# The products of the attention in plain float32 in place of three products of halves

**Profiler page.** The page is one execution under the profiler, slowest core; times in us unless marked ns, Lnnn a source line. Parts: engine busy times, 40 slices in busy tenths (PEclk is TensorE's granted clock), DMA queues, the critical chain, the costliest instruction groups (busy, mean ns, idle before and its releaser), DMA issues.

```text
span 249.0 us, 4807 instructions
## 1 busy us (share of the span) xinstructions
PE 241.9 (97%) x1594; PEld 217.8 (87%) x1594; DVE 169.3 (68%) x376; ACT 126.8 (51%) x226; POOL 117.1 (47%) x132
## 2 busy tenths in 40 slices
PE   7899989999999999999999999999999999999994
PEld 6789877899888988899888988899888998899884
DVE  3689997677684966777684966767684974457353
ACT  2576476645437534645446534546356444644460
POOL 2622794673067704574067613475057622565250
PEclk9999999999999999999999999999999999999999
DMA  7963450000200010000200001000200002000202
GB/s 224 345 200 106 149 170 1 1 3 1 84 3 0 1 65 21 0 0 0 84 0 0 0 33 51 0 0 0 84 0 0 0 3 81 0 3 0 84 3 84
DMA packets 11307, 11.75 MB, mean 47 GB/s; under 512 B 416, under 2 KB 11040, under 8 KB 11296
## 3 DMA queue, kind: packets, MB, share of 16 engines
q1 hardware_dynamic: 10480, 10.81, 13.5%
q10 hardware_dynamic: 816, 0.79, 0.9%
HBM read 7.41 MB, written 4.19 MB: 47 GB/s over the span
## 4 chain that ended last, share of the span: by engine, by line
PE 89%; DVE 4%; DMA 2%; ACT 1%; issue 1%; POOL 1%; SPq 0%; POOLq 0%
PE up L364 33%; PE a_bank L294 33%; PE d_bank L387 16%; PE a_bank L285 4%; DMA wat<-in_L_attn_w_attn_dram 2%; PE d_bank L410 2%; DVE z_lo L687 1%; DVE above L778 1%; DVE below L778 1%; ACT x2T_hi L523 1%; POOL rstd L859 1%; DVE x2T_lo L687 1%; ACT w12T L576 0%; PE up L285 0%; PE d_bank L402 0%
## 5 line engine op out<-in xcount | busy, mean ns | idle before, releaser
L874 POOL TENSOR_TENSOR hid_lo<-hid,hid_hi 128x512 fp32r<-128x512 f32 x39 | 50.9, 1305 | 95.0 <-ACT hid_hi L562 95.0
L364 PE MATMUL up<-x2T_hi,w12T 128*128 128x512 f32 x176 | 69.7, 396 | 0.8 <-ACT w12T L576 0.6
L364 PE MATMUL up<-x2T_lo,w12T 128*128 128x512 f32 x176 | 69.6, 396 | 0.0
L739 DVE TENSOR_TENSOR hid<-up,gate 128x512 f32<-128x512 f32 (+1 forms) x48 | 33.0, 687 | 45.7 <-ACT gate L553 45.4
L562 ACT ACTIVATE hid_hi<-hid 128x512 fp32r<-128x512 f32 x40 | 25.2, 630 | 31.5 <-DVE hid L739 31.5
L387 PE MATMUL d_bank<-w3T,hid_hi 128*128 128x256 f32 x160 | 40.7, 291 | 0.0
L364 PEld LDWEIGHTS up<-x2T_hi,w12T 128*128 128x128 f32 x176 | 33.1, 188 | 8.0 <-ACT w12T L576 0.8
L364 PEld LDWEIGHTS up<-x2T_lo,w12T 128*128 128x128 f32 x176 | 33.0, 188 | 7.0
L387 PE MATMUL d_bank<-w3T,hid_lo 128*128 128x256 f32 x160 | 39.1, 281 | 0.0
L553 ACT ACTIVATE gate<-up 128x512 f32<-128x512 f32 x40 | 23.5, 587 | 19.7 <-PE up L364 19.6
L681 DVE TENSOR_SCALAR xn<-xs,mv,rstd 128x256 f32 (+1 forms) x64 | 29.2, 507 | 2.1 <-POOL rstd L859 1.3
(11 more groups left out here) (126 smaller groups left out, 513.9 us busy)
## 6 DMA issues: line engine op xcount, KB each, us to landing
xs<-in_L_attn_x_dram SPq DMA_DIRECT2D x7, 512.0 KB, 4.2
out_dram<-xs SPq DMA_DIRECT2D x7, 512.0 KB, 2.9
w_n<-in_L_ffn_w_dram SPq DMA_DIRECT2D x2, 640.0 KB, 5.9
w_n<-in_L_ffn_w_dram SPq DMA_DIRECT2D x1, 704.0 KB, 8.1
wat<-in_L_attn_w_attn_dram SPq DMA_DIRECT2D x1, 512.0 KB, 5.7
out_dram<-xs SPq DMA_DIRECT2D x2, 256.0 KB, 2.2
xs<-in_L_attn_x_dram ACTq DMA_DIRECT2D x1, 256.0 KB, 3.6
xs<-in_L_attn_x_dram SPq DMA_DIRECT2D x1, 256.0 KB, 3.2
```

The source lines that it names most:

```text
L364: last = pe.matmul(up_bank[n % 2][g][:, :], w12T[:, k, c, :], part[:, k, :], start=(at == 0), stop=(at == 2 * KD - 1))
L739: dve.tensor_tensor(hid[rows, n % 2, :], up_bank[n % 2][1 if n < HC else 0][rows, :], gate[rows, n % 2, :], ALU.mult).then_inc(hid_ready, 1)
L874: pool.tensor_tensor(o, i, h.bitcast(F32), ALU.subtract).then_inc(hid_lo_ready, 1)
```

**Old kernel.**

- time, median of 3 runs: 252.26 us (250.58 to 252.41)
- span of the profiled execution: 249.0 us
- TensorE matmul busy: 241.9 us (97%)
- TensorE weight load busy: 217.8 us (87%)
- VectorE busy: 169.3 us (68%)
- ScalarE busy: 126.8 us (51%)
- GpSimd busy: 117.1 us (47%)
- mean granted TensorE clock: 1.000

**Task.**

```python
def attn(x, w_attn, w_o):                     # W = 128
    q, k, v = split(x @ w_attn.T, 3)
    q = q / W
    # windows of 128 queries; keys of the window before and of its own
    sim = einsum('bwie,bwje->bwij', bq, bk2)
    sim = where(keep, sim, 0.0)
    attn = square(relu(sim))
    out = einsum('bwij,bwje->bwie', attn, bv2)
    return out @ w_o.T

def ffn(x, w1, w2, w3):                       # quantize: -1, 0 or 1 by the mean of abs(w)
    hidden = sigmoid(x @ quantize(w1).T) * (x @ quantize(w2).T)
    return hidden @ quantize(w3).T

x = x + attn(layernorm(x), w_attn, w_o)       # x: (8, 512, 256) float32
x = x + ffn(layernorm(x), w1, w2, w3)
```

**Modification.** All operands of the attention's products are kept once, in plain float32. `three` becomes `product`, one matmul for each pair of operands. VectorE copies each filled attention bank to SBUF (`keep`), and ScalarE's `_hi` drains and GpSimd's `at_low` go away; the two composed weights are copied by ScalarE alone. The feed-forward part and its halves (`x2T_hi`, `x2T_lo`, `hid_hi`, `hid_lo`) stay, and so does the order of TensorE's program.

```diff
-        m_hi, m_lo = sb("m_hi", [P, KD, D], F32R), sb("m_lo", [P, KD, D], F32R)
-        wvo_hi, wvo_lo = sb("wvo_hi", [P, KD, D], F32R), sb("wvo_lo", [P, KD, D], F32R)
+        mT, wvo = sb("mT", [P, KD, D]), sb("wvo", [P, KD, D])
...
-            def three(out_ap, terms):
-
-                n = len(terms) * 3
-                at = 0
-                for lh, ll, rh, rl in terms:
-                    for l, r in ((lh, rh), (lh, rl), (ll, rh)):
-                        last = pe.matmul(out_ap, l, r, start=(at == 0), stop=(at == n - 1))
-                        at += 1
+            def product(out_ap, terms):
+
+                for at_, (l, r) in enumerate(terms):
+                    last = pe.matmul(out_ap, l, r, start=(at_ == 0), stop=(at_ == len(terms) - 1))
                 return last
...
-                    three(bk[:, :], [(m_hi[:, k, ms], m_lo[:, k, ms], x_hi[:, k, :], x_lo[:, k, :])
-                                     for k in range(KD)]).then_inc(a_full, 1)
+                    product(bk[:, :], [(mT[:, k, m * P:(m + 1) * P], xt[:, k, :]) for k in range(KD)]).then_inc(a_full, 1)
...
-                        last = three(bk[:, (j % 2) * D:(j % 2 + 1) * D],
-                                     [(x_hi[:, k, js], x_lo[:, k, js], wvo_hi[:, k, :], wvo_lo[:, k, :])
-                                      for k in range(KD)])
+                        last = product(bk[:, (j % 2) * D:(j % 2 + 1) * D],
+                                       [(xt[:, k, j * P:(j + 1) * P], wvo[:, k, :]) for k in range(KD)])
...
-                        last = three(bk[:, c0:c0 + 2 * P],
-                                     [(x_hi[:, k, js], x_lo[:, k, js], z_hi[:, k, qs], z_lo[:, k, qs])
-                                      for k in range(KD)])
+                        last = product(bk[:, c0:c0 + 2 * P],
+                                       [(xt[:, k, j * P:(j + 1) * P], z[:, k, q0:q0 + 2 * P]) for k in range(KD)])
...
-                            terms.append((at_hi[:, g, c:c + P], at_lo[:, g, c:c + P], u_hi[:, j, :], u_lo[:, j, :]))
-                        last = three(bk[:, (i % 2) * D:(i % 2 + 1) * D], terms)
+                            terms.append((at[:, g, c:c + P], u[:, j, :]))
+                        last = product(bk[:, (i % 2) * D:(i % 2 + 1) * D], terms)
...
-                act.activation(sc_sq[:, h, cols], sc_pos[:, h, cols], ACT.Square, scale=1.0 / WINDOW).then_inc(sq_ready, 1)
-                act.activation(at_hi[:, h, cols], sc_pos[:, h, cols], ACT.Square, scale=1.0 / WINDOW).then_inc(at_hi_ready, 1)
+                act.activation(at[:, h, cols], sc_pos[:, h, cols], ACT.Square, scale=1.0 / WINDOW).then_inc(at_ready, 1)
...
-            def low(b, stage, h, hi, dst):
-
-                dve.wait_ge(a_hi, highs_of(b, stage, B - 1) + h + 1)
-                dve.tensor_tensor(dst, bank_of(b, stage, h)[:, :], hi.bitcast(F32), ALU.subtract).then_inc(a_drained, 1)
+            def keep(b, stage, h, dst):
+
+                dve.wait_ge(a_full, turn_of(b, stage, B - 1) + h + 1)
+                dve.tensor_copy(dst, bank_of(b, stage, h)[:, :]).then_inc(a_drained, 1)
...
-            dve.tensor_tensor(m_lo[:, :, :].rearrange("p k d -> p (k d)"), d_bank[0][:, :],
-                              m_hi[:, :, :].rearrange("p k d -> p (k d)").bitcast(F32), ALU.subtract).then_inc(comp_done, 1)
...
-                hid_low(f, 1)
-                hid_low(f, 2)
-                at_low(a)
-                hid_low(f, 3)
-                hid_low(f, 4)
+                for n in (1, 2, 3, 4):
+                    hid_low(f, n)
```

More of the change, by code:

```diff
@@ L43 @@
                (0, X2T): 16}
-FIRST_HIGHS = {(0, XT): 0, (0, ZT): 2, (0, UV): 4, (1, XT): 6, (1, ZT): 8, (1, UV): 10, (0, X2T): 12}
 def turn_of(b, stage, last):
@@ L55, in turn_of @@
     return b * A_USES + 2 + 2 * stage
[L58 to L66, removed]
 def build(nc, x, w_attn, w_o, w1, w2, w3, out):
@@ L124, in build @@
         xn1, xn2 = sb("xn1", [P, NB, D]), sb("xn2", [P, NB, D])
-        xT_hi, xT_lo = sb("xT_hi", [P, KD, T], F32R), sb("xT_lo", [P, KD, T], F32R)
+        xT, xT_first = sb("xT", [P, KD, T]), sb("xT_first", [P, KD, T])
         x2T_hi, x2T_lo = sb("x2T_hi", [P, KD, T], F32R), sb("x2T_lo", [P, KD, T], F32R)
-        z_hi, z_lo = sb("z_hi", [P, KD, T], F32R), sb("z_lo", [P, KD, T], F32R)
-        u_hi, u_lo = sb("u_hi", [P, NB, D], F32R), sb("u_lo", [P, NB, D], F32R)
+        z = sb("z", [P, KD, T])
+        u = sb("u", [P, NB, D])
         sc_pos = sb("sc_pos", [P, 2, 512])
-        sc_sq = sb("sc_sq", [P, 2, 512])
-        at_hi, at_lo = sb("at_hi", [P, 2, 512], F32R), sb("at_lo", [P, 2, 512], F32R)
+        at = sb("at", [P, 2, 512])
         gate = sb("gate", [P, 2, T])
@@ L148, in build @@
         comp_full = sem("comp_full")
-        comp_hi, comp_done = sem("comp_hi"), sem("comp_done")
+        comp_done = sem("comp_done")
         wo_turned = sem("wo_turned")
@@ L160, in build @@
         a_full = sem("a_full")
-        a_hi = sem("a_hi")
         a_drained = sem("a_drained")
-        sq_ready, at_hi_ready, at_lo_ready = sem("sq_ready"), sem("at_hi_ready"), sem("at_lo_ready")
+        at_ready = sem("at_ready")
         up_full, gate_ready = sem("up_full"), sem("gate_ready")
         hid_ready = sem("hid_ready")
+        x2T_hi_ready = sem("x2T_hi_ready")
         hid_hi_ready, hid_lo_ready, hid_lo_last = sem("hid_hi_ready"), sem("hid_lo_ready"), sem("hid_lo_last")
@@ L209, in xT_of @@
         def xT_of(b):
-            return (x2T_hi, x2T_lo) if isinstance(b, int) and b == 0 else (xT_hi, xT_lo)
+            return xT_first if isinstance(b, int) and b == 0 else xT
         def low_of(n):
@@ L286, in turn @@
                     last.then_inc(a_full, 1)
-            def three(out_ap, terms):
-                n = len(terms) * 3
-                at = 0
-                for lh, ll, rh, rl in terms:
-                    for l, r in ((lh, rh), (lh, rl), (ll, rh)):
-                        last = pe.matmul(out_ap, l, r, start=(at == 0), stop=(at == n - 1))
-                        at += 1
+            def product(out_ap, terms):
+                for at_, (l, r) in enumerate(terms):
+                    last = pe.matmul(out_ap, l, r, start=(at_ == 0), stop=(at_ == len(terms) - 1))
                 return last
             def z_products(b):
-                x_hi, x_lo = xT_of(b)
+                xt = xT_of(b)
                 for m in range(KD):
                     bk = a_take(b, ZT, m, need=XT)
-                    ms = slice(m * P, (m + 1) * P)
-                    three(bk[:, :], [(m_hi[:, k, ms], m_lo[:, k, ms], x_hi[:, k, :], x_lo[:, k, :])
-                                     for k in range(KD)]).then_inc(a_full, 1)
+                    product(bk[:, :], [(mT[:, k, m * P:(m + 1) * P], xt[:, k, :]) for k in range(KD)]).then_inc(a_full, 1)
             def u_products(b):
-                x_hi, x_lo = xT_of(b)
+                xt = xT_of(b)
                 for h in range(2):
@@ L311, in u_products @@
                     for j in (2 * h, 2 * h + 1):
-                        js = slice(j * P, (j + 1) * P)
-                        last = three(bk[:, (j % 2) * D:(j % 2 + 1) * D],
-                                     [(x_hi[:, k, js], x_lo[:, k, js], wvo_hi[:, k, :], wvo_lo[:, k, :])
-                                      for k in range(KD)])
+                        last = product(bk[:, (j % 2) * D:(j % 2 + 1) * D],
+                                       [(xt[:, k, j * P:(j + 1) * P], wvo[:, k, :]) for k in range(KD)])
                     last.then_inc(a_full, 1)
             def scores(b):
-                x_hi, x_lo = xT_of(b)
+                xt = xT_of(b)
                 for h, parts in enumerate(([(0, 0, 0), (1, P, 2 * P)], [(3, 2 * P, 0), (2, 2 * P, 2 * P)])):
@@ L324, in scores @@
                     for j, q0, c0 in parts:
-                        js, qs = slice(j * P, (j + 1) * P), slice(q0, q0 + 2 * P)
-                        last = three(bk[:, c0:c0 + 2 * P],
-                                     [(x_hi[:, k, js], x_lo[:, k, js], z_hi[:, k, qs], z_lo[:, k, qs])
-                                      for k in range(KD)])
+                        last = product(bk[:, c0:c0 + 2 * P],
+                                       [(xt[:, k, j * P:(j + 1) * P], z[:, k, q0:q0 + 2 * P]) for k in range(KD)])
                     last.then_inc(a_full, 1)
@@ L338, in attend @@
                     bk = a_take(b, YA, h, need=UV)
-                    pe.wait_ge(at_lo_ready, b * 2 + h + 1)
+                    pe.wait_ge(at_ready, b * 2 + h + 1)
                     for i in (2 * h, 2 * h + 1):
@@ L360, in up @@
                 for g, c in enumerate(chunks):
[L361 to L366, removed]
+                    last = product(up_bank[n % 2][g][:, :], [(w12T[:, k, c, :], part[:, k, :]) for k in range(KD)
+                                                             for part in (x2T_hi, x2T_lo)])
                 last.then_inc(up_full, 1)
@@ L518, in _ @@
```

(94 more changed lines are left out.)

**Effect.** Slower: a run takes 6.4% more time than it did.

The changed kernel takes 267.42 us (267.28 to 267.47, 4 runs), the kernel before beside it 251.42 us: 1.0638 times as long, with a 95% interval of 1.0593 to 1.0683. The span of the profiled execution went from 249.0 to 265.6 us, 16.6 us more. The four runs of the kernel before lie in two pairs (250.50 and 250.58, 252.26 and 252.41 us) and its profiled execution goes with the shorter one, so that the spans grew by more than the 16.0 us of the medians.

What follows compares the result with a forecast made beforehand. TensorE was taken to bound the kernel, so only its own time counts: 252.3 us before, plus 25 us for dearer passes over eight blocks, minus 2 us in the opening, gives 275 us, range 269 to 280 us.

Steps and rivals of the forecast that it cites:

- That TensorE sets the pace: One block of the repeated body: TensorE busy for all of 28.30 us, so work taken off the other engines lies off the path.
- That a plain product is two passes which cost more than three of halves: Attention products: 0.458 us for a plain float32 product against 3 x 0.12 = 0.36 us for the three halves.
- The price of a pass: Attention products: 0.229 us per plain pass of 256 columns, twice that for 512; 14.2 us a block, 3.1 us more.
- That 2 us come back in the opening: Opening, TensorE idle 1 us of 24: VectorE loses two subtractions and drains skip ScalarE, taken as 2 us back.
- The strongest way to a faster kernel: Loop passes at the halves' 0.12 us, 0.229 us only in the opening: 29.5 us saved, 223 us; chance of faster 0.04.

**Why the prediction was wrong: the right direction and mechanism, a pass priced 6% too high.**

**The main cause.** The kernel became slower, 251.42 to 267.42 us, because TensorE is the bound of every step of the repeated body and the two plain float32 passes of a product take longer than its three passes of halves, 0.43 us against 0.36 us at 256 columns. With the drains of the changed kernel and three float32r passes for each product the time was 249.60 us and a step 28.28 us; with the drains of the kernel before and one plain product the time was 269.21 us and a step 30.64 us. Those are the steps of the kernel before (28.28 us) and of the changed kernel (30.64 us): the drains make no difference there, the passes all of it.

**That TensorE sets the pace, and that relief of the other engines is worth nothing in the repeated body: right.** The two mixed kernels of the paragraph above show it, as does TensorE's busy time, which is the whole of the step in all four kernels.

**That a plain product is two passes which cost more than three of halves: right in sign.** A block has 27 products. On the chain their 81 passes took 11.08 us before, and their 54 passes take 13.42 us after, 1.21 times as long. The Trainium skill, "FP8 and Floating Point Precision", section "TensorE Precision Notes", counts four passes of the array for true float32. The trace agrees in substance: it shows two matmul records for a plain product, and each takes 1.8 times the 0.119 us of a float32r pass at 256 columns. By that count alone, four against three, the attention of a block would grow by a third, to an estimated 14.8 us; the measured 13.42 us decides.

**The price of a pass: the step that failed.** The forecast took 0.229 us for a pass of 256 columns, from the 1.83 us between the start of the composition's eight plain passes and the start of the work behind them. In the trace of the kernel before, the first of those eight and the three behind it show more:

```profile
7.00 0.48 PE L410 MATMUL d_bank<-wat 128*128 128x256 f32 x1 [1.13 <-DMA wat<-in_L_attn_w_attn_dram]
...
7.32 0.81 PE L410 MATMUL d_bank<-wat 128*128 128x256 f32 x3
```

The first pass has a duration of 0.48 us where the others have 0.379, and the second starts 0.32 us after the first. From there on the distance is (0.81 - 0.38) / 2 = 0.215 us: seven passes of that and one of 0.32 are the 1.83 us. The extra 0.1 us comes once in that run, with its first pass, and the forecast put an eighth of it into every pass of every block. What makes a first pass longer was not tested, and it is not the same everywhere: in the repeated body of the changed kernel the sixteen passes of u have no such extra (3.45 us on the chain, 0.216 us each), and the eight of z have about 0.06 us (3.50 us on the chain, where 8 x 0.43 is 3.44). The mis-sized term is therefore the pass of 256 columns, 0.229 us in the forecast and 0.216 us measured. Per block the forecast said 14.2 us for the attention and 13.42 us was measured: 3.1 us more was promised, 2.34 us came. Over eight blocks that is 6.2 us of the 7.6 us between 275 and 267.4 us. Most of the other 1.4 us lies in where the sum began: at 252.26 us, one of the longer runs of the kernel before, while the execution whose span grew by 16.6 us goes with the shorter ones (250.5 to 250.6 us).

**That 2 us come back in the opening, from TensorE's idle time there and from drains that no longer pass through ScalarE: right in size, half right in reason.** The forecast took the 2 us without a sum, so that the size fits is in part luck. Blocks 0 and 1 put 2.34 + 0.64 + 0.61 = 3.59 us more passes into the opening (a whole attention, and z and u of another), and the first `up` starts 1.53 us later, at 38.00 us for 36.47: about 2.1 us came back. With the new drains and the old passes the first `up` starts at 35.33 us, so the drains alone give 1.14 us. But with the old drains and the new passes it starts at 39.00 us, 2.53 us later and not 3.59: about 1.1 us of the additional passes falls into time that TensorE had lost to waits anyway. Such a wait lies in the eight transposes ahead of the first `up`, in which the kernel before waited for VectorE's normalised block (`xn`). Its chain there and the row of the transposes on TensorE's timeline:

```profile
33.13 0.48 DVE xn L681
33.66 0.67 PE d_bank L285 x2
...
33.23 1.52 PE L285 MATMUL d_bank<-ident,xn 128*128 128x128 f32 x8
```

The same row with the old drains and the new passes:

```profile
36.15 1.04 PE L285 MATMUL d_bank<-ident,xn 128*128 128x128 f32 x8
```

That is 0.48 us of the 1.1 us. Between the scores of block 0 and the second half of its weighted sum the chain of the kernel before runs over VectorE for 5.4 us:

```profile
22.78 0.56 DVE sc_pos L715
23.34 0.80 DVE below L778
24.14 1.84 DVE above L778
25.97 0.60 DVE z_lo L687
26.57 0.94 DVE below L778
27.52 0.61 DVE z_lo L687
```

TensorE was idle for only 0.4 us of that, as it had block 1's z and the transposes of the ternary weights to do meanwhile. How the rest of the 1.1 us divides is open. In the changed kernel this stretch of the chain is TensorE's alone, with block 0's scores and block 1's z in one row:

```profile
20.26 6.99 PE a_bank L277 x24
```

**The strongest way to a faster kernel, plain passes that run in the loop at the 0.12 us of the halves, for 223 us: it did not come.** In the repeated body as in the opening a pass of 512 columns takes 0.43 us and one of 256 columns 0.216 us, at a granted clock of 1.00 throughout, which is the level of 2.4 GHz.

**What to carry to other kernels.**

Where TensorE is busy for the whole of a step, count its passes by pace and columns first; fewer matrix instructions (54 for 81 in a block's attention) and less work on the other engines were worth nothing there. Here three float32r passes cost 0.36 us and one plain float32 product 0.43 us at 256 columns, so splitting operands into halves paid, as the other engines had room for the splits. Take the pace of a pass from the middle of a run of equal passes: a distance that includes the first one can be too long, and a loop multiplies the error.

**What the runs showed of the hardware.**

At a granted clock of 1.00 a plain float32 pass cost in proportion to its columns: 0.43 us for 512 and 0.216 us for 256, about 0.84 ns per column, with a weight load of 0.19 us beside either. So a product of two passes is 1.68 ns per column. A float32r pass took 0.233 us for 512 columns (sixteen of `up` in 3.73 us), 0.456 ns per column, and 0.119 us for 256, 0.465 ns. Three of these are about 1.4 ns, and that is why the products grew by 21% and not by a third: a float32r pass cost somewhat more than a quarter of a plain product. What costs it the excess was not tested.
